# A graph layer with 412,500 edges: more of the row gather moved from GpSimd to the queues of ScalarE and SyncE

### What does this kernel compute?

```python
def _mlp(h, W, b, gamma, beta):          # norm over all rows, per column
    h = relu(h @ W + b)
    return gamma * (h - mean(h, 0)) * rsqrt(var(h, 0) + 1e-5) + beta

# x: 12500 x 96, row/col: 412500 (sorted by col), edge_attr: 412500 x 4
node_feat = _mlp(x, W_node, ...)
edge_feat = _mlp(edge_attr, W_edge, ...)
message = concatenate([x[row], x[col], edge_feat], axis=1)   # 412500 x 288
message = _mlp(message, W_msg, ...)
agg = segment_sum(message, col, num_segments=12500)
out = layernorm(x + agg + node_feat, axis=-1)
```

### What does the change do?

Four tiles instead of two of the last super of each iteration are fetched row by row: 512 rows, 320 by ScalarE in the first 18 steps (20 or 16 each), 192 by SyncE in the last 17 (12 or 8 each). SyncE reads the first node of four gathered supers with one register load. In the prelude seven supers (24, 32, ... 72) have their last tile fetched row by row by SyncE, and the split of the edge features into three bf16 parts is done in halves between ScalarE and VectorE with the remainder in PSUM; the sum of squares of the node features moves from ScalarE to VectorE. Semaphores that only mark a passed wait become one.

```diff
+PRE = tuple(range(24, 80, 8))
 FETCHED = PER - 1
-FROM, ROWS = 3, 8
+FT = 4
+ROW_SPLIT = (0, 48, P)
+FROM = (3, 0)
+ROWS = ((12, 12, 12, 12, 12, 8, 12, 12, 12, 12, 12, 8, 12, 12, 12, 12, 8),
+        (20, 16, 20, 16, 20, 16, 20, 16, 16, 20, 16, 20, 16, 20, 16, 20, 16, 16))
+NQH = 16
...
         def fetch_rows(eng, e, kind, i, u):
 
-            if not FROM <= u < FROM + 16:
+            if not FROM[e] <= u < FROM[e] + len(ROWS[e]):
                 return
-            j = (u - FROM) * ROWS
+            j, n = sum(ROWS[e][:u - FROM[e]]), ROWS[e][u - FROM[e]]
             if j == 0:
                 eng.wait_ge(ridx_in[e], 16 * (i + 1))
                 eng.wait_ge(hpre_done, PER * i + 3)
-                eng.sem_inc(rows_turn[e], 1)
+                eng.sem_inc(passed, 1)
             _, values = nc.values_load_multi_w_load_instructions(
-                ridx[e][0:1, j:j + ROWS], engines=[kind], min_val=0, max_val=NP,
+                ridx[e][0:1, j:j + n], engines=[kind], min_val=0, max_val=NP,
                 skip_runtime_bounds_check_because="src holds numbers of nodes")
-            for m in range(ROWS):
-                p = 64 * e + (j + m) // 2
-                eng.dma_start(GX[p:p + 1, m % 2, :], tabA[bass.ds(values[m], 1), :]).then_inc(rows_in[e], 16)
+            for m in range(n):
+                p = ROW_SPLIT[e] + (j + m) // FT
+                eng.dma_start(GX[p:p + 1, (j + m) % FT, :], tabA[bass.ds(values[m], 1), :]).then_inc(rows_in[e], 16)
...
+            def prelude_fetch(f, part):
+                if part == 0:
+                    with nc.allow_non_contiguous_dma(reason="indices of single rows"):
+                        sp.dma_start(pidx[0:1, :], srcT[:, f * TS + TS - 1:f * TS + TS].rearrange("p o -> o p"))\
+                            .then_inc(pidx_in, 16)
+                    sp.wait_ge(spilled[f % RS], 16 * (f // RS))
+                    sp.wait_ge(pidx_in, 16 * (PRE.index(f) + 1))
+                    sp.sem_inc(passed, 1)
+                for j in (16 * part, 16 * part + 8):
+                    _, values = nc.values_load_multi_w_load_instructions(
+                        pidx[0:1, j:j + 8], engines=[mybir.EngineType.SP], min_val=0, max_val=NP,
+                        skip_runtime_bounds_check_because="src holds numbers of nodes")
+                    for m in range(8):
+                        sp.dma_start(G[j + m:j + m + 1, f % RS, (TS - 1) * C:TS * C], tabA[bass.ds(values[m], 1), :])\
+                            .then_inc(prow_in, 16)
+
+            for b in range(4):
+                sp.wait_ge(a_out[b], 16 * (QT + (b == 0)))
             for s in range(EARLY[-1][-1] + 1, NE):
                 spill_super(s)
+                for f in PRE:
+                    if 0 <= s - (f - 8) < 8:
+                        prelude_fetch(f, s - (f - 8))
...
-                    load_bw(s, b)
+                    if not spilled_step(u) and ring_step(u) % 4 == 0:
+                        group = firsts(s)
+                    load_bw(s, b, None if spilled_step(u) else group[ring_step(u) % 4])
...
             def gather(s, table):
-                for t in range(TS - 2 * (s in fetched)):
+                for t in range(TS - FT * (s in fetched) - in_prelude(s)):
...
-                act.wait_ge(nrel_done, q + 1)
-                act.activation(ps[0:C, 6 + b, :], chunk, ACT.Square, accum_out=nsQ[:, q:q + 1]).then_inc(nsq_done, 1)
+                if e is not None:
...
+                    act.activation(eP, half(e), ACT.Copy).then_inc(e_p0, 1)
+                    act.activation(half(e, 0), half(e), ACT.Copy).then_inc(e_p0, 1)
                 act.wait_ge(b_r1, q + 1)
                 act.activation(bbS[:, q % 3, :, 1, :], rows_b, ACT.Copy).then_inc(b_p2, 1)
+                if e is not None:
+                    act.wait_ge(e_r1, e + 1)
+                    act.activation(half(e, 1), eP, ACT.Copy).then_inc(e_p1, 1)
...
+            for q in range(QB):
+                e = half_at(q)
+                b_first(q)
+                dve.wait_ge(nrel_done, q + 1)
+                at = ps[0:C, 6 + q % 2, :]
+                dve.scalar_tensor_tensor(out=at, in0=at, scalar=0.0, in1=room[0:C, q * NQ:(q + 1) * NQ],
+                                         op0=ALU.max, op1=ALU.mult, accum_out=nsQ[:, q:q + 1]).then_inc(nsq_done, 1)
+                if e is not None:
+                    dve.wait_ge(e_p0, 2 * e + 2)
+                    step(dve.tensor_tensor(eP, eP, half(e, 0), ALU.subtract), e_r1)
+                b_last(q)
+                if e is not None:
+                    dve.wait_ge(e_p1, e + 1)
+                    step(dve.tensor_tensor(half(e, 2), eP, half(e, 1), ALU.subtract), split_done)
```

More of the change, by code:

```diff
@@ L64, in gnn_kernel @@
     HX = C1 + W
+    assert all(sum(ROWS[e]) == (ROW_SPLIT[e + 1] - ROW_SPLIT[e]) * FT for e in range(2))
     assert C == 96 and ED == 4 and EP == (NS + 1) * SE and NL * LC <= EP and NE % RS == 0 and NS == PER * NIT + 3
@@ L91, in gnn_kernel @@
         Gs = sb("Gs", [P, TS * C])
-        GX = sb("GX", [P, 2, C])
-        ridx = [sb(f"ridx{e}", [1, P], I32) for e in range(2)]
+        pidx = sb("pidx", [1, P], I32)
+        GX = sb("GX", [P, FT, C])
+        ridx = [sb(f"ridx{e}", [1, (ROW_SPLIT[e + 1] - ROW_SPLIT[e]) * FT], I32) for e in range(2)]
         NDR = -(-(NS + 1) // P)
@@ L107, in gnn_kernel @@
         idx = sb("idx", [P, 2], I32)
-        base = sb("base", [1, NS + 1], I32)
+        base = sb("base", [1, NS + 2], I32)[0:1, 1:NS + 2]
         ident = sb("ident", [P, P])
@@ L234, in gnn_kernel @@
         split_done = sem("split_done")
+        e_p0 = sem("e_p0")
+        e_r1 = sem("e_r1")
+        e_p1 = sem("e_p1")
         st_pe = sem("st_pe")
@@ L243, in gnn_kernel @@
         stage_set = sem("stage_set")
-        pool_turn = sem("pool_turn")
-        dve_turn = sem("dve_turn")
-        act_turn = sem("act_turn")
         z_done = sem("z_done")
@@ L258, in gnn_kernel @@
         rows_in = [sem(f"rows_in{e}") for e in range(2)]
-        rows_turn = [sem(f"rows_turn{e}") for e in range(2)]
+        pidx_in = sem("pidx_in")
+        prow_in = sem("prow_in")
+        passed = sem("passed")
         xt_copied = sem("xt_copied")
@@ L320, in ring_step, with in_prelude @@
             return u - sum(u > v for v in SPILLED)
+        def in_prelude(s):
+            return s in PRE
         def is_fetched(s):
@@ L326, in load_rows_idx @@
         def load_rows_idx(eng, e, i):
[L328 to L331, removed]
+            with nc.allow_non_contiguous_dma(reason="indices of single rows"):
+                eng.dma_start(ridx[e][0:1, :].rearrange("o (p t) -> o p t", t=FT),
+                              srcT[ROW_SPLIT[e]:ROW_SPLIT[e + 1], bass.ds(super_at(i, FETCHED) * TS + TS - FT, FT)]
+                              .unsqueeze(0)).then_inc(ridx_in[e], 16)
         def fetch_rows(eng, e, kind, i, u):
-            if not FROM <= u < FROM + 16:
+            if not FROM[e] <= u < FROM[e] + len(ROWS[e]):
                 return
-            j = (u - FROM) * ROWS
+            j, n = sum(ROWS[e][:u - FROM[e]]), ROWS[e][u - FROM[e]]
             if j == 0:
@@ L355, in attrs, with half_at, half @@
             return pieces[:, bass.ds(first, n)].unsqueeze(1).to_broadcast([3 * ED, 3, n])
+        def half_at(q):
+            return next((h for h in range(NQH) if h * QB // NQH == q), None)
+        HC = XC // 2
+        eP = ps[:, 4:6, :].rearrange("p b n -> p (b n)")[:, 0:HC]
+        def half(h, g=None):
+            b = h // 2 % 2
+            rows = part[b] if g is None else piece[b][g]
+            return rows[:, (h % 2) * HC:(h % 2 + 1) * HC]
         def seg_of(q):
@@ L393, in spill_super @@
             def spill_super(s):
-                sp.wait_ge(gathered[s % 2], (s // 2 + 1) * (16 * TS))
+                sp.wait_ge(gathered[s % 2], (s // 2 + 1) * (16 * TS) - 16 * sum(f <= s and f % 2 == s % 2 for f in PRE))
+                if in_prelude(s):
+                    sp.wait_ge(prow_in, 16 * P * (PRE.index(s) + 1))
                 sp.dma_start(spill[s:s + 1, :, :].rearrange("o p n -> (o p) n"), G[:, s % RS, :])\
@@ L428, in _ @@
                     spill_super(s)
-                for q in range(3 * k, 3 * k + 3):
+                for q in range((2 * k - 1) * QB // NQH + 1 if k else 0, (2 * k + 1) * QB // NQH + 1):
                     store_b(q)
-                sp.wait_ge(split_done, k + 1)
+                sp.wait_ge(split_done, 2 * k + 2)
                 for g in range(3):
@@ L435, in _ @@
                     load_part(k + 2)
-            for q in range(3 * XP, QB):
+            for q in range((NQH - 1) * QB // NQH + 1, QB):
                 store_b(q)
@@ L457, in load_dl, with firsts, load_bw @@
                     .then_inc(dl_in[b], 16)
-            def load_bw(s, b):
-                first = sp.value_load(base[0:1, bass.ds(s, 1)], min_val=0, max_val=N)
+            def firsts(s):
+                _, values = nc.values_load_multi_w_load_instructions(
```

(63 more changed lines are left out.)

### What did one profiled run look like?

The page is one execution under the profiler, slowest core; times in us unless marked ns, Lnnn a source line. Parts: engine busy times, 40 slices in busy tenths (PEclk is TensorE's granted clock), DMA queues, the critical chain, the costliest instruction groups (busy, mean ns, idle before and its releaser), DMA issues.

```text
span 4114.7 us, 77251 instructions
## 1 busy us (share of the span) xinstructions
PE 3223.6 (78%) x18852; PEld 2722.2 (66%) x18852; DVE 1800.1 (44%) x3347; ACT 1267.8 (31%) x1876; POOL 3063.4 (74%) x3244
## 2 busy tenths in 40 slices
PE   6778888258888888887788887778788788887877
PEld 5452222057787787777777777777777777777776
DVE  3669999323343333333333333333333333333335
ACT  0428898212222222222222222222222222222224
POOL 7777777777777777777777777777777777777774
PEclk9999999998887777887878878887877878778776
DMA  7755555333444444444434444443443444434342
GB/s 219 262 179 140 140 142 142 95 92 89 96 99 95 97 94 93 97 93 96 96 91 97 93 97 96 93 99 89 97 95 93 95 92 98 95 92 99 92 96 63
DMA packets 294061, 444.56 MB, mean 108 GB/s; under 512 B 136994, under 2 KB 146524, under 8 KB 289268
## 3 DMA queue, kind: packets, MB, share of 16 engines
q1 hardware_dynamic: 179005, 250.02, 20.9%
q0 software_dynamic: 101888, 156.70, 19.4%
q10 hardware_dynamic: 12652, 32.64, 3.2%
HBM read 379.74 MB, written 59.30 MB: 107 GB/s over the span
## 4 chain that ended last, share of the span: by engine, by line
POOL 71%; issue 25%; PE 1%; SPq 1%; DMA 1%; DVE 1%; ACT 0%; POOLq 0%; DVEq 0%; ACTq 0%
POOL G L557 71%; PE ps L783 1%; SPq L373 1%; PE ps L941 0%; DMA tabA<-Hpre 0%; DMA G<-tabA,idx_all 0%; POOL G L606 0%; POOLq L575 0%; DVE bst L1283 0%; DVE mv L1274 0%; PE ps L874 0%; SPq L369 0%; ACT G L734 0%; ACT HXb L739 0%; DVE sd L1269 0%
## 5 line engine op out<-in xcount | busy, mean ns | idle before, releaser
L557 POOL DMA_INDIRECT G<-tabA,idx_all x3120 | 2966.6, 951 | 978.8 <-issue 976.7
L863 PEld LDWEIGHTS ps<-w3p,rO 97*128 97x128 f32 x6448 | 1232.9, 232 | 74.6 <-issue 22.7
L863 PE MATMUL ps<-w3p,rO 97*128 97x96 f32 x6448 | 1267.3, 335 | 0.0
L874 PE MATMUL ps<-HXb 128*97 128x137 f32 x6448 | 1119.7, 341 | 186.0 <-DVE gacc L1142 173.6
L874 PEld LDWEIGHTS ps<-HXb 128*97 128x97 f32 x6448 | 1032.4, 210 | 214.0 <-DVE gacc L1142 199.1
L1116 DVE TENSOR_TENSOR Hpre<-ps,G 128x768 f32<-128x768 f32 x303 | 290.2, 958 | 1421.6 <-DMA G<-tabA,idx_all 1232.8
L676 ACT ACTIVATE rO<-ps 96x1024 f32<-96x1024 f32 x404 | 411.6, 1019 | 1207.4 <-issue 899.8
L866 PE MATMUL ps<-Bw,rO 120*128 120x96 bf16 x3224 | 744.5, 231 | 0.0
L683 ACT ACTIVATE HXb<-Hpre 128x768 f32<-128x768 f32 x403 | 341.4, 847 | 1296.7 <-DVE Hpre L1116 1099.7
L847 PE MATMUL ps<-eaS,weS 96*96 96x512 bf16 x808 | 288.9, 443 | 512.8 <-DMA eaS<-pieces 304.8
L1103 DVE TENSOR_TENSOR rO<-dlB,ps 120x1024 bf16<-120x1024 bf16 x404 | 491.2, 1216 | 176.8 <-DMA dlB<-dloc_rows 175.6
(11 more groups left out here) (133 smaller groups left out, 1039.8 us busy)
## 6 DMA issues: line engine op xcount, KB each, us to landing
dlB<-dloc_rows SPq DMA_DIRECT2D x404, 240.0 KB
G<-tabA,idx_all POOLq DMA_INDIRECT x3120
GX<-tabA SPq DMA_DIRECT2D x2560, 0.4 KB
GX<-tabA ACTq DMA_DIRECT2D x2560, 0.4 KB
spill<-G SPq DMA_DIRECT2D x80, 384.0 KB, 3.7
Gs<-spill SPq DMA_DIRECT2D x80, 384.0 KB
room<-pieces ACTq DMA_DIRECT2D x101, 288.0 KB
eaS<-pieces SPq DMA_DIRECT2D x404, 72.0 KB
```

Source lines behind the costliest of these rows:

```text
L557: pool.indirect_dma_start(G[:, s % RS, t * C:(t + 1) * C], None, table, bass.IndirectOffsetOnAxis(ap=idx_all[:, s * TS + t:s * TS + t + 1] ...
L863: pe.matmul(o, rE[:, b, t * P:(t + 1) * P], w3p[:, :], start=True, stop=False)
L874: last = pe.matmul(ps[0:C1, 6 + b, 0:HX], HXb[:, b, t, 0:C1], HXb[:, b, t, :], start=(t == 0), stop=(t == TS - 1))
```

### What were the times without the change?

| what | value |
|---|---|
| median of 3 runs | 4115.29 us |
| profiled execution | 4116.55 us, span 4114.7 us |
| TensorE busy | 3223.6 us (78%), granted clock 0.839 |
| VectorE busy | 1800.1 us (44%) |
| ScalarE busy | 1267.8 us (31%) |
| GpSimd busy | 3063.4 us (74%) |
| chain that ended last | GpSimd 71%, issue 25%, all others under 2% each |

### What was expected?

GpSimd's gathers pace the old kernel; ScalarE's queue was to pace the changed one at 160 us per iteration against 156. Twenty iterations at 4 us more, 80 us, less 9 in the prelude, gave 4185 us, range 4055 to 4255.

### What happened to the run time?

Change in run time: +8.1%.

The changed kernel took 4449.07 us (median of 4 runs, 4437.56 to 4454.99), against 4113.87 us of the kernel before (median of 4): a ratio of 1.0811, 95% interval 1.0786 to 1.0835. It is 335 us slower.

A forecast was written before the change was run, and what follows sets the result against it.

The forecast's parts named there:

- GpSimd's part: GpSimd's queue: 47 gathers fewer at 1.24 us, 58 us off, 50 in the loop; 154 us per iteration, kernel near 4057 us.
- ScalarE as the new limit: Loop: ScalarE's queue at 160 us passes GpSimd's 154; late relus fill the ten-slot ring, GpSimd waits; 80 us over twenty iterations.
- the size of ScalarE's iteration: ScalarE's queue: 148 us for 18 steps with rows plus some 12 us for the rest, 160 us per iteration.
- The register load: ScalarE's address loads: from 724 ns for 8 numbers and SyncE's 447 ns for one, about 0.04 us per further row.
- The batch of 16 rows: ScalarE's row transfers: 0.38 us each; with the register load 0.42 us per added row, 7.5 us per 16-row step.
- The turn of the loop: ScalarE at the iteration's turn: 3.93 us from relu to relu, with two steps without rows some 12 us by estimate.
- The step of 4.14 us with 8 rows: ScalarE before the change, taken as free of waits: 4.14 us relu to relu, 3.03 us of it eight row transfers.
- SyncE was not in the sum: SyncE's queue: named as receiving work, but only ScalarE's was doubted; no time was given for SyncE's rows.
- The prelude: Before the loop: seven gathers fewer save 9 us; dearer conversions lie before 750 us with time to spare.

### Why the direction was right and the size wrong

**Main cause.** The changed kernel is slower because ScalarE's instruction queue cannot issue 320 row transfers per iteration, with their register loads and its relus, in the 155 us that GpSimd needs for the remaining gathers. With only ScalarE's rows issued one by one, and SyncE's in one transfer per step, the kernel still took 4410.8 us, of 4449.1; with both queues' rows in one transfer per step (as many bytes of rows, 7680 fewer of some 305,700 packets) it took 4028.3 us. So issuing the rows one by one, register loads included, costs 421 us, and ScalarE's part alone is 383 of them. The wait fits: GpSimd stood 395 us for ring slots that ScalarE freed late, 19.8 per iteration, and the iteration was 19.5 us longer (174.6 against 155.1) than with the row issues taken away.

**GpSimd's part.** I forecast that 47 gathers at 1.24 us leave its queue, 50 us of that in the loop, and an iteration of 154 us if nothing else moved. With the row issues taken away the iteration was 155.1 us, against 157.5 before: 48 us over 20 iterations; the kernel took 52 us less than the 4080.3 us of the new prelude with the old loop. This step held, and the gain is there; it is spent elsewhere. The iteration of before, which I put at 156 us, was 157.5.

**ScalarE as the new limit.** I forecast that ScalarE's queue would pass GpSimd's pace, that its late relus would let the ring of ten slots fill, and that GpSimd would then wait. That is what the trace shows: GpSimd's waits for freed slots went from 2.1 to 395 us.

**The step that failed: the size of ScalarE's iteration.** I put it at 148 us for the 18 steps with rows and 12 us for the rest, 160 us. In one iteration of the changed kernel, from 2499.07 to 2671.68 us, the 18 steps took 158.1 us and the rest 14.5, 172.6 in all; the mean over the run was 174.6. Twenty times 14.6 us is 292 us; the whole miss is 264 (4449 against 4185, and beyond my range, which ended at 4255). By estimate the rest is 30 us that I added too much by counting from 156 us and not 157.5, 29 that the prelude saved beyond my 9, and some 35 the other way: the first iteration, from the start of the loop to its addition of the fetched rows, took 52 us more than before (244.5 against 192.3), where the later ones took 17 more. What held the first one up was not traced. Three terms were too small:

- The register load. From 724 ns for 8 numbers on ScalarE and 447 ns for one on SyncE I took 0.04 us per further number. It was 1196 ns for 16 and 1466 for 20, about 0.06: 0.15 and 0.26 us more than forecast per step, 3.6 us per iteration.
- The batch of 16 rows took 6.3 us on average, not 6.1, 2 us over ten such steps; a batch of 20 took the 7.6 us that 0.38 us per row give.
- The turn of the loop. The first 20-row step was counted as any other, 9.2 us, but took 12.1, because the relu in it had to wait for the chain of TensorE and VectorE to restart. The two bare steps and the turn took 14.5 us, not 12.

Together they are some 11 of the 12.6 us in this iteration. The step of 4.14 us with 8 rows, from which I started, I called free of waits, though its row puts the second relu behind TensorE. That relu began 0.13 us after its batch, and those of the changed kernel 0.12 to 0.13 us after theirs, so this reading is not where the sum failed.

**SyncE was not in the sum.** I priced ScalarE and put SyncE's 192 rows at nothing, without a reason. With ScalarE's rows in one transfer per step, SyncE, still sending its rows one by one, gave 166.5 us per iteration and 4264.2 us. That is 236 us above the 4028.3 us of the run that had both queues' rows in one transfer per step, which was 86 us faster than the kernel before. Beside ScalarE it adds 38 us, so it is a small part of the miss of 264, but the version that relieved only ScalarE stayed slower than the kernel before. In the changed kernel it shows where ScalarE's rows pause: the two bare steps and the turn took 14.5 us there, and 11.9 with SyncE's rows in one transfer per step. One relu in that stretch (2649.91 us) waits for a TensorE that waits for edge features sent late.

**The prelude.** I counted the seven gathers, 9 us, and took the changed conversions of the edge features for a cost that has time to spare. It saves 38 us: with the old loop behind it the kernel took 4080.3 us instead of 4118.1, ratio 0.9907. The loop began 37 us earlier (814 against 851 us), since GpSimd, not the arithmetic, sets when the first 80 supers are spilled. Only some 9 of these are the seven gathers. Most of the rest are gathers that no longer stretch: between 89 and 850 us 25 gathers of the kernel before took over 1 us, 22.7 us more in all than at the usual 0.94, and none did with the new prelude. Some 7 us more are pauses between gathers (16.5 us before, 9.1 after). From 100 to 200 us GpSimd ran 63 gathers before and 76 after. The seven gathers and the changed conversions were not run apart.

The Trainium skill, "DMA: Bandwidth & Descriptors", section "Issuing engines are not separate DMA queues", says that starting transfers from several engines at once saves only sequencer time, "which is usually small relative to the DMA itself". No run here shows how long the transfer of one row itself takes. Its issue decides here: a row of 384 bytes holds ScalarE's queue for 0.38 us, and 512 of them per iteration on two queues set the pace.

**What stays open.** ScalarE's issues and register loads were taken away together, so their shares were not run apart; by the trace of the changed kernel the loads are 6% of the chain and the transfers 26%. The runs with one transfer per step also read other addresses and moved fewer packets; no run changed these alone. The granted TensorE clock averaged 0.839 before, 0.79 after and 0.854 with both queues' rows in one transfer per step. How much of the loop's restart that costs was not tested; TensorE had 9% of the chain.

### What carries over to other kernels?

The busy share of an engine, as the page counts it, leaves its queue work out: ScalarE was busy for 28% of the span and its queue set the pace. Before moving work to a queue, write down its whole iteration (transfers, register loads with their growth, its own instructions, the turn of the loop) beside the pace it must keep, and do that for every queue that receives work, as each may exceed it. When one queue does, look at what it also carries: here the relus that free the ring and the loads that feed TensorE went late behind the rows.

### What did the runs show of the hardware that was not expected?

Writing one row to two places held ScalarE's queue for 568 ns per transfer, against 213 for one place, while one transfer of 16 or 20 rows at a fixed address held it 643 to 872 ns. The count of rows alone does not give what a transfer costs the queue; what else does, the pattern or the fixed address, was not run apart.

A gather on GpSimd stretches while VectorE works from SBUF to SBUF. The timeline of the kernel before, first of GpSimd and then of VectorE, in the split of the edge features:

```profile
96.84 0.94 POOL L557 DMA_INDIRECT G<-tabA,idx_all  x1 [0.30 <-issue]
98.09 2.21 POOL L557 DMA_INDIRECT G<-tabA,idx_all  x1 [0.30 <-issue]
100.61 1.22 POOL L557 DMA_INDIRECT G<-tabA,idx_all  x1 [0.30 <-issue]
```

```profile
97.64 1.84 DVE L1025 TENSOR_TENSOR X<-X 128x1616 f32<-128x1616 f32 x1
...
100.71 1.00 DVE L1028 CAST X<-X 128x1616 bf16<-128x1616 f32 x1
```

The gather begun at 98.09, inside the subtraction of two SBUF operands, took 2.21 us instead of 0.94; the one overtaken by the cast at 100.71 ended 0.12 us after it. In the new prelude, where VectorE's subtractions have one operand in PSUM and ScalarE makes the casts, the gathers of these microseconds took 0.94 and 0.95 us. This is a reading of two traces; no run changed the operands alone. The Trainium skill, "SBUF — State Buffer", section "Who interferes with whom", states that a VectorE instruction with two SBUF inputs contends with a GpSimd instruction that reads SBUF, and that a cast can do so too; a gather reads its indices there, and the trace agrees with 2.21 us.
